# Two tiles of the second output projection block placed ahead of the last attention item's values

### What does this kernel compute?

```python
q = (x @ Wq); k = (x @ Wk); v = (x @ Wv)          # 16 query heads, 4 key/value heads of 128
scores = einsum(q, k) / 128, masked to a band of 512 keys
probs = softmax(scores)
out = einsum('bhnqk,bhnkd->bhnqd', probs, vb)     # "values"
x = layernorm(x + out @ Wo)                       # "output projection"
x = layernorm(x + (silu(x @ Wg.T) * (x @ Wu.T)) @ Wd.T)
```

### What was edited?

The last values item (items count one for four heads of one tile) moves from step 137, between two quarters of tile 6 of block 0, to step 140, behind that tile and behind two tiles of block 1, ahead of the last tile of block 0. VectorE takes the results in the new order; `wpos` gives the place of each tile in the order of finishing, which the semaphores count. GpSimd's load for block 2 still waits for the end of block 0, which is now the tenth finished tile. Matmuls, copies and transfers are the same ones as before.

```diff
+        def wpos(b, j):
+            if (b, j) == (0, 7):
+                return 9
+            if b == 1 and j < 2:
+                return 7 + j
+            return 8 * b + j
...
+            def values(m):
...
+            def wo_tile(b, j):
+                if j == 0 or (b, j) == (1, 2):
+                    t.wait_ge(ld_wo[b % 2], (64, 128, 128)[b - 1])
+                if b > 1:
+                    t.wait_ge(ve_wo, wpos(b - 1, j) + 1)
+                elif j < 4:
+                    t.wait_ge(ac_exp, NIT)
+                elif j < 6:
+                    t.wait_ge(ve_wo, wpos(0, j + 2) + 1)
+                else:
+                    t.wait_ge(ve_pv, 25 + j)
+                for h in range(HQ):
+                    mm = t.matmul(bank(j), attn[:, T * h + 128 * j:T * h + 128 * j + 128],
+                                  wo[b % 2][:, 512 * h:512 * h + 512], start=(h == 0), stop=(h == HQ - 1))
+                mm.then_inc(pe_wo, 1)
...
-                if n >= LAG and n % 4 == LAG % 4 and n - LAG < NIT:
-                    m = (n - LAG) // 4
...
+                if n >= LAG and n % 4 == LAG % 4 and n - LAG < NIT - 4:
+                    values((n - LAG) // 4)
+                if n == NIT + 12:
+                    wo_tile(1, 0)
+                    wo_tile(1, 1)
+                    values(NIT // 4 - 1)
...
             for b in range(1, 4):
-                t.wait_ge(ld_wo[b % 2], (64, 128, 128)[b - 1])
-                for j in range(NQT):
...
+                for j in range(2 if b == 1 else 0, NQT):
+                    wo_tile(b, j)
...
-            for n in range(NIT + 18):
+            for n in range(NIT + 14):
...
                 if n >= 117 and n % 4 == 1:
-                    j = (n - 117) // 4
...
+                    add_wo(0, (n - 117) // 4)
+            add_wo(1, 0)
+            add_wo(1, 1)
+            attn_out(NIT // 4 - 1)
+            add_wo(0, NQT - 1)
...
             for b in range(2, 4):
-                g.wait_ge(pe_wo, 8 * (b - 1))
+                g.wait_ge(pe_wo, (10, 16)[b - 2])
```

More of the change, by code:

```diff
@@ L257, in _ @@
                 mm.then_inc(pe_p, 1)
+            def values(m):
+                g, qt = m // 8, m % 8
+                for r in range(4):
+                    t.wait_ge(ld_pt[4 * (m % 2) + r], 16 * (m // 2 + 1))
+                if m >= 2:
+                    t.wait_ge(ve_pv, m - 1)
+                for b in range(5):
+                    vo = 512 * (qt + KT[b]) + 128 * g
+                    mm = t.matmul(bank(6 + m % 2), vT[:, vo:vo + 128],
+                                  pT[m % 3][:, 512 * b:512 * b + 512], start=(b == 0), stop=(b == 4))
+                mm.then_inc(pe_pv, 1)
+            def wo_tile(b, j):
[13 more added lines that the diff above has]
+                mm.then_inc(pe_wo, 1)
             t.wait_ge(ld_msk, 32)
@@ L543, in _, with attn_out, add_wo @@
                                 ALU.mult).then_inc(ve_p, 1)
-            for n in range(NIT + 18):
+            def attn_out(m):
+                g, qt = m // 8, m % 8
+                v.wait_ge(pe_pv, m + 1)
+                out = attn[:, T * 4 * g:T * 4 * g + 4 * T].rearrange("p (h q) -> p h q", h=4)
+                v.tensor_copy(out[:, :, 128 * qt:128 * qt + 128],
+                              bank(6 + m % 2).rearrange("p (h q) -> p h q", h=4)).then_inc(ve_pv, 1)
+            def add_wo(b, j):
+                if b == 0:
+                    v.wait_ge(ld_xr0[j], 16)
+                else:
+                    v.wait_ge(ld_xr[b - 1][j // 4], 64)
+                v.wait_ge(pe_wo, wpos(b, j) + 1)
+                sl = Sx[j][:, 512 * b:512 * b + 512]
+                v.tensor_tensor(sl, sl, bank(j if b > 0 else 4 + j % 2), ALU.add).then_inc(ve_wo, 1)
+            for n in range(NIT + 14):
                 if n < NIT:
@@ L551, in _ @@
                     v.reciprocal(rec[m % 8][:, :], sums[m % 8][:, :]).then_inc(ve_rec, 1)
[L552 to L558, removed]
-                if n >= 117 and n % 4 == 1:
-                    j = (n - 117) // 4
-                    v.wait_ge(ld_xr0[j], 16)
-                    v.wait_ge(pe_wo, j + 1)
-                    v.tensor_tensor(Sx[j][:, 0:512], Sx[j][:, 0:512], bank(4 + j % 2), ALU.add).then_inc(ve_wo, 1)
+                if n > LAG and n % 4 == (LAG + 1) % 4 and n - LAG - 1 < NIT - 4:
+                    attn_out((n - LAG - 1) // 4)
+                if n >= 117 and n % 4 == 1:
+                    add_wo(0, (n - 117) // 4)
[3 more added lines that the diff above has]
+            add_wo(0, NQT - 1)
             for j in range(NQT):
-                v.wait_ge(ve_wo, j + 1)
+                v.wait_ge(ve_wo, wpos(0, j) + 1)
                 v.bn_stats(bst[j][:, 0:6], Sx[j][:, 0:512]).then_inc(ve_bn, 1)
@@ L569, in _ @@
                 for j in range(NQT):
[L570 to L575, removed]
+                    if b > 1 or j > 1:
+                        add_wo(b, j)
+                    v.wait_ge(ve_wo, wpos(b, j) + 1)
+                    v.bn_stats(bst[j][:, 6 * b:6 * b + 6], Sx[j][:, 512 * b:512 * b + 512]).then_inc(ve_bn, 1)
                     if b == 2 and j >= 6:
```

### What did one profiled run look like?

The page is one execution under the profiler, slowest core; times in us unless marked ns, Lnnn a source line. Parts: engine busy times, 40 slices in busy tenths (PEclk is TensorE's granted clock), DMA queues, the critical chain, the costliest instruction groups (busy, mean ns, idle before and its releaser), DMA issues.

```text
span 1669.5 us, 24042 instructions; the slowest of 8 cores (1663.0 to 1669.5 us)
## 1 busy us (share of the span) xinstructions
PE 1628.3 (98%) x7644; PEld 740.9 (44%) x7644; DVE 941.7 (56%) x1592; ACT 444.4 (27%) x629; POOL 303.9 (18%) x459
## 2 busy tenths in 40 slices
PE   6999999999799999999999999999999999999997
PEld 2444444444344444444444444444444444444443
DVE  0116666645678777777803331787777777344555
ACT  0116665402342333233210111223332332000022
POOL 6015555611000100101000000001001011011143
PEclk9999999999899999999999999999999999999999
DMA  9969999987877654444558678654444445897122
GB/s 148 176 107 139 145 149 162 161 165 175 140 139 137 129 112 91 90 88 77 100 117 176 132 145 158 131 101 77 86 92 89 89 76 104 173 221 134 26 87 115
DMA packets 161497, 206.96 MB, mean 124 GB/s; under 512 B 109536, under 2 KB 111712, under 8 KB 160224
## 3 DMA queue, kind: packets, MB, share of 16 engines
q0 software_dynamic: 40576, 136.33, 47.3%
q1 hardware_dynamic: 119504, 60.45, 17.3%
q10 hardware_dynamic: 1296, 8.65, 1.3%
HBM read 282.98 MB, written 25.17 MB: 185 GB/s over the span
## 4 chain that ended last, share of the span: by engine, by line
PE 94%; DMA 3%; POOL 1%; DVE 1%; issue 1%; ACT 0%; SPq 0%; DVEq 0%; ACTq 0%; POOLq 0%
PE ps L362 46%; PE ps L432 22%; PE ps L308 6%; PE ps L459 5%; PE ps L344 5%; PE ps L296 2%; DMA wk<-wk_os 2%; PE ps L233 2%; PE ps L278 1%; PE ps L280 1%; PE ps L325 1%; PE ps L285 1%; PE ps L255 1%; PE ps L247 1%; PE ps L241 1%; DMA yC<-y1b 1%
## 5 line engine op out<-in xcount | busy, mean ns | idle before, releaser
L432 PE MATMUL ps<-wd,ht 128*128 128x512 bf16 x1664 | 359.5, 379 | 0.7 <-DVE wd L522 0.7
L432 PEld LDWEIGHTS ps<-wd,ht 128*128 128x128 bf16 x1664 | 162.7, 98 | 197.3 <-issue 1.5
L362 PE MATMUL ps<-yT,cmb 128*128 128x512 f16 x1024 | 228.9, 382 | 11.7 <-DVE yT L615 11.7
L362 PE MATMUL ps<-yA,raw 128*128 128x512 f16 x1024 | 226.2, 379 | 0.0
L362 PE MATMUL ps<-yC,cmb 128*128 128x512 f16 x1024 | 226.2, 379 | 0.0
L362 PEld LDWEIGHTS ps<-yT,cmb 128*128 128x128 f16 x1024 | 100.7, 98 | 134.8 <-issue 15.7
L1046 POOL DMA_DIRECT2D raw<-wg_is x64 | 34.4, 537 | 682.5 <-PE ps L362 599.4
L362 PEld LDWEIGHTS ps<-yA,raw 128*128 128x128 f16 x1024 | 100.2, 98 | 120.8
L362 PEld LDWEIGHTS ps<-yC,cmb 128*128 128x128 f16 x1024 | 100.2, 98 | 120.8
L547 DVE TENSOR_REDUCE mins<-ps 128x1 f32<-128x640 f32 x128 | 105.3, 822 | 79.3 <-PE ps L285 79.2
L915 ACT ACTIVATE raw<-raw 128x2048 f16<-128x2048 f16 x64 | 121.8, 1904 | 49.0 <-DMA raw<-wg_is 47.7
(11 more groups left out here) (117 smaller groups left out, 1728.8 us busy)
## 6 DMA issues: line engine op xcount, KB each, us to landing
raw<-wg_is POOLq DMA_DIRECT2D x64, 512.0 KB, 6.8
raw<-wu_is POOLq DMA_DIRECT2D x64, 512.0 KB, 8.8
wd<-wd_bs POOLq DMA_DIRECT2D x52, 512.0 KB, 8.3
wq<-wq_os POOLq DMA_DIRECT2D x16, 512.0 KB, 34.1
wo<-wo_bs POOLq DMA_DIRECT2D x16, 512.0 KB, 7.3
Sx<-x_res POOLq DMA_DIRECT2D x32, 256.0 KB, 6.8
y1s<-Sx ACTq DMA_DIRECT2D x8, 1024.0 KB, 4.6
ybk<-y1s SPq DMA_DIRECT2D x32, 256.0 KB, 11.2
```

The source lines that it names most:

```text
L362: mm = t.matmul(bank((14 * p + x) % 8), w[:, 128 * k:128 * k + 128], y[:, 512 * k:512 * k + 512], start=(k == 0), stop=(k == 7))
L432: mm = t.matmul(bank(j), hcols((4 * s + c) % HALF, 128 * j, 128), wd[w % 4][:, 512 * c:512 * c + 512], start=(n == 0 and c == 0), stop=(n ...
```

### How fast was the old version?

| | |
|---|---|
| time, median of 3 runs (lowest to highest) | 1673.16 us (1673.02 to 1675.7) |
| profiled execution: its own time, its span on the slowest core | 1671.09 us, 1669.5 us |
| TensorE busy (matmul) | 1628.3 us, 98% |
| TensorE's waits for the transposes of the last item, cores 0 to 7 | 0.9, 2.5, 0, 1.1, 0, 0.6, 1.1, 1.8 us |
| load of wo by L1055, from issue to landing, min/median/max of 8 | 7.3/14.2/20.7 us |
| load of dsc (1 MB), issued at 341.2 us | 6.7 us to landing |
| idle time of TensorE before the feed-forward part (L362, waiting for VectorE) | 11.7 us |

### What happened to the run time?

Change in run time: -0.19%.

The changed kernel takes 1671.03 us (median of 20 runs) against 1673.99 us (20 runs of the kernel before, beside them): a ratio of 0.9981, 95% interval 0.9974 to 0.9989. That is a gain of 0.19%, some 3 us. In some executions, whatever the kernel, the cores of a die run at a lower clock and the time is longer; the medians hold all runs, the ratios are taken without those.

What follows compares the result with a forecast made beforehand. TensorE was taken as the limit: 4.0 us won on core 1, but cores 3 and 0 then slowest near 1667, some 2 us less than 1669.5. Forecast 1671.2 us, within 1667.5 and 1675.5.

Steps and rivals of the forecast that it cites:

- this hole: TensorE on core 1, in front of the last values item: idle 2.54 us waiting for its transposes; the change would cover it.
- The price of the hole on the slowest core: Core 1: 2.54 us idle plus 0.5 x 2.10 and 0.07 x 6.50 of slow clock, 4.0 us in all.
- the next slowest cores of one execution: Cores 3 and 0, at 1668.0 and 1667.7 us beside 1669.5, would limit the gain to some 2 us.
- The most likely outcome named, no change that counts: Whole kernel: time the same, chance 0.6, against faster 0.27 and slower 0.13.
- The way to a slower end: Third block's weights covered by 20.7 us, not 27.6, with dsc beside: 3 to 5 us late, about 1677 us; slower 0.13.
- the 1 MB load of dsc: Falls beside the load of the third block's weights after the change; part of the way to about 1677 us.

### Why was the prediction right, and what it had wrong?

**The main cause was the one forecast.** The kernel became 3 us faster because TensorE no longer stands still in front of the last values item. The prediction said that the change removes this hole, and nothing else of weight. Before, TensorE stood still there for up to 2.5 us on six of eight cores, waiting for the last transposes. After the change no core waits there, and the stretch from the last score to the feed-forward part falls from 102.2 to 101.3 us in the mean of the cores (100.9 us is the stretch with no wait in it). Two other ways of taking the hole away gave the same time: the item moved by three quarters of a tile and no tile drawn ahead, 0.9981 (0.9964 to 0.9999) of before, and six residual loads issued behind the last transposes with TensorE's order untouched, 0.9979 (0.9969 to 0.9989). The change itself has 0.9981 (0.9974 to 0.9989). With the tiles drawn ahead and the item in its old place there was no gain, 1.0027 (0.9997 to 1.0056).

**The hole is a matter of the DMA engines.** GpSimd issued six loads of 256 KB in front of the last transposes; with the loads issued later the transposes landed in 2.7 us instead of 4.7 (median, core 1), and no core waited. The prediction took the wait as given and did not ask who made it.

**The price of the hole on the slowest core was right, the effect on the time somewhat small.** The sum of 4.0 us on core 1 (2.54 us idle, 1.5 us of slow clock) agrees with its stretch, 105.0 against 100.9. From there the prediction took the next slowest cores of one execution, with holes of 1.1 and 0.9 us, and got a gain of 2 us; it measured 3.0 (1.8 to 4.4 by the interval), so 2 us is not ruled out. The term in doubt is the hole of the slowest core over many executions: the holes are not fixed to cores, and longer ones come. One would have been 4.1 us in the run with the item moved alone (a wait of 1.5 us behind 2.6 us of cover), and one was 3.45 us in the run with the item in its old place. With the residual loads later, the mean of all cores fell by 1.8 us (1668.8 to 1667.0) and the slowest core by 4.5 us in the median (1674.0 to 1669.5). That fits a slowest of eight that picks the long holes, but only one execution of each kernel has a trace, so this is argued and not shown. That the forecast of 1671.2 us came so near to the 1671.03 us is in part luck: it started from 1673.16 us, the longer series has 1673.99 us for the kernel before, and the larger gain made up for it. The most likely outcome named, no change that counts, is fair for 0.19%, though the gain is clear of noise.

**The way to a slower end was the right mechanism on the wrong load.** The prediction feared for the weights of block 2, which had only 96 matmuls to cover them. They came in time with two tiles drawn ahead; block 3's did not, although 128 matmuls still cover them. Both are issued by GpSimd, and block 3's stand behind all that it has issued since block 0's end. The distance from there to block 3's start fell from 55.2 to 48.3 us (256 and 224 matmuls at 0.216 us). Block 3's weights landed at the same time whenever their load was issued: their last landing came 47.9 us after the first load of block 2's weights in the kernel before, 48.0 us with one tile drawn ahead, 47.2 us with two and 48.1 us with four (means of the eight cores), while their own first issue moved forward from 27.6 to 24.2, 20.7 and 13.8 us. It came 51.7 us after it where six residual loads had been moved just ahead of both in the queue, in the order of before. So the transfers ahead set the landing, and not the issue. What GpSimd issues up to there, eight loads of weights, six of residual and four of the feed-forward part, makes 7680 KB; six more residual loads are issued right behind. From 353 to 404 us one core moved 9.62 MB at 189 GB/s with its DMA engines busy nearly throughout. So the slowest landing of a weight load, counted from its issue, rose from 17.3 to 20.7 us to 23.9 to 26.5 us, and two or three cores wait 0.5 to 1.2 us. With one tile drawn ahead the wait was gone; with four it was 4.8 to 7.6 us on every core, part of it in front of block 2, and the kernel some 0.3% slower in the median (1678.8 against 1673.0 us). The Trainium skill (DMA: Bandwidth & Descriptors, "Two DMAs through the same engine are not ordered") says that within one queue of one DMA engine the descriptors start in order; the trace agrees as far as it goes, since on core 3 block 3's weights, behind ten loads for block 2 and the feed-forward part in GpSimd's queue besides block 2's own, took up to 26.5 us to land.

**Moving dsc beside the weights was not the point.** The prediction named the 1 MB load of dsc as a part of that risk. With it issued after the first tile of block 3, the weights of block 3 landed 47.3 us after the first load of block 2's, against 47.2 us with dsc beside them, and four cores still waited, 0.6 to 2.5 us. The kernel was slower than before, 1.0030 (1.0012 to 1.0048). A part of that may come from the load's new place: four transposes in front of the feed-forward part took 14.9 us where the changed kernel has 12.4 (core 3), and four cores waited 0.5 to 1.8 us for such transposes.

**What stays open.** Whether the 0.5 to 1.2 us given back at block 3 show in the time: one tile drawn ahead has no such wait, and its 0.9984 (0.9972 to 0.9997) can't be told from the 0.9981 of two.

### What carries over to other kernels?

A wait of the busiest engine for a late transfer can be covered by reordering that engine or removed by moving the traffic that delays the transfer; ask for the cause first, since here six loads issued later did what the new order of TensorE does, and left no wait at all. Drawing work ahead shortens the time that later loads have, and issuing a load earlier doesn't help it where the queue ahead of it sets its landing: follow every load in the queue up to the first one that was nearly late, not only the next. On several cores with one time, read a stretch on all cores, and don't take one execution's slowest core for the rule.

### What did the runs show of the hardware?

What a wait of TensorE cost here was not its length alone. A wait of 1.8 us (core 7 before) cost 2.0 us of the stretch and the clock stayed at 1.00; one of 2.5 us (core 1 before) cost 4.1 us and one of 3.45 us (the item in its old place, core 5) 6.4 us, each followed by microseconds at a granted clock of 0.50, the level of 1.2 GHz.
